# A graph attention kernel whose first 140 pairs of edge groups use one range of 128 nodes per pair

### What does this kernel compute?

```python
q = (x @ Wq + bq); k = (x @ Wk + bk); v = (x @ Wv + bv); e = edge_attr @ We
k_e = k[src] + e
v_e = v[src] + e
alpha = einsum('ehd,ehd->eh', q[dst], k_e) / sqrt(16)
a = exp(alpha - m[dst])                      # m: maximum over the edges of a node
out = segment_sum(a / z[dst] * v_e, dst)     # z: sum of a over the edges of a node
x_r = x @ Wskip + bskip
beta = sigmoid(concat([out, x_r, out - x_r]) @ Wbeta)
out = layernorm(beta * x_r + (1 - beta) * out) * gamma + beta_ln
return layernorm(x + (x + relu(out)))
```

### What was edited?

The number of ranges (called windows in the new code) goes from 392 to 252: one for each of the first 140 pairs, two for each of the 56 others. In a wide pair one load brings 128 query rows for all 1024 edges, the eight matmuls of the sums add into one bank, one eviction and one store follow. The edges' distances are taken from the pair's first node. The join at the end has 126 partitions with 2 rows each in place of 98 with 4, and one unit of output in place of two.

```diff
-FP = PAIRS // 2
-FK = GROUPS // FP
+WIDE = 140
+WINDOWS = WIDE + 2 * (PAIRS - WIDE)
+REAL_WINDOWS = WINDOWS - 1
+FK = 2
+FP = WINDOWS // FK
...
-ALL_UNITS = UNITS + 2
+ALL_UNITS = UNITS + FK // 2
...
+def parts(q):
+    return 1 if q < WIDE else 2
...
             def load_queries(q):
-                nodes = [window(2 * q + u) for u in range(2)]
+                nodes = [window(2 * q + u) for u in range(parts(q))]
                 if q >= 2:
                     sp.wait_ge(q_ok, 2 * q - 2)
                     sp.sem_inc(store_free, 1)
-                for u in range(2):
+                for u in range(parts(q)):
                     sp.dma_start(q_win[:, 2 * (q % 2) + u, :], q_tab[bass.ds(nodes[u], P), :]
...
-                        if 2 * q - 7 < REAL_GROUPS:
-                            store(2 * q - 7)
+                        if parts(q - 4) == 2 and q - 4 < PAIRS - 1:
+                            store(q - 4, 1)
...
+            def node_sums(q, par, first_use=False):
+                wide = parts(q) == 1
+                queries_and_skips(q)
+                if wide:
+                    turns(q)
+                for u in range(2):
+                    if u and not wide:
+                        turns(q)
+                    pe.wait_ge(hoten_ok, 2 * q + u + 1)
+                    if u == 0:
+                        pe.wait_ge(denom_ok, q + 1)
+                        pe.wait_ge(wv_ok, 2 * q + 2)
+                    if not first_use and not (wide and u):
+                        pe.wait_ge(sums_ok, done_by(q - 1, u))
+                    for t in range(TILES_G):
+                        mm = pe.matmul(sum_ps[1 if wide else u][:, 0:AC], hot_en[:, 2 * par + u, t, :], wv[:, 2 * par + u, t, :],
+                                       start=(t == 0 and not (wide and u)), stop=(t == TILES_G - 1 and not (wide and u == 0)))
+                    if u or not wide:
+                        mm.then_inc(sum_ok, 1)
...
+            def sums_out(q, par, i=None):
+                for u in range(parts(q)):
+                    act.wait_ge(sum_ok, before(q) + u + 1)
+                    if i is not None:
+                        act.wait_ge(sums_st, 16 * done_by(q - 2, u))
+                        act.wait_ge(rows_st[par], 16 * i)
+                    act.copy(sums[:, 2 * par + u, :], sum_ps[u if parts(q) == 2 else 1][:, 0:AC]).then_inc(sums_ok, 1)
```

More of the change, by code:

```diff
@@ L46 @@
 PAIR = TILES_Q * P
-FP = PAIRS // 2
-FK = GROUPS // FP
+WIDE = 140
[3 more added lines that the diff above has]
+FP = WINDOWS // FK
+HALF = PAIRS // 2
+EDGE_ROWS = 9
 BLOCK = 4
@@ L77, with before, done_by @@
 STEPS = PAIRS + 22
+def parts(q):
+    return 1 if q < WIDE else 2
+def before(q):
+    return min(q, WIDE) + 2 * max(0, q - WIDE)
+def done_by(q, u):
+    return before(q) + min(u + 1, parts(q))
 def plan():
@@ L92, in plan @@
                 p0 += p0 % 2
-            ready.append(min(REAL_GROUPS, 2 * p0 - 8))
+            ready.append(min(REAL_WINDOWS, before(min(p0 - 4, PAIRS))))
         else:
@@ L102, in plan @@
     last = max(max(steps) for steps in at.values())
-    assert last < STEPS and max(ready) == REAL_GROUPS == GROUPS - 1
+    assert last < STEPS and max(ready) == REAL_WINDOWS
     return at, ready
@@ L176, in build @@
         neg_rel = sb("neg_rel", [P, TILES])
[L177 to L180, removed]
+        first = sb("first", [1, WINDOWS])
+        first_b = sb("first_b", [P, WINDOWS])
+        rel_rows = sb("rel_rows", [HALF, 2 * PAIR], BF16)
+        bad = sb("bad", [P, 5])
         bad_all = sb("bad_all", [P, 1])
@@ L206, in build @@
         ends = sb("ends", [P, 2])
[L209 to L212, removed]
+        edge_i = sb("edge_i", [FP, EDGE_ROWS, FK], I32)
+        edge_f = sb("edge_f", [FP, EDGE_ROWS, FK])
+        highs = sb("highs", [HALF, 4])
+        over = sb("over", [HALF, 4])
+        gaps = sb("gaps", [FP, 2, FK])
         unit_end = sb("unit_end", [FP, 1])
@@ L217, in build @@
         pair_id = sb("pair_id", [FP, PAIRS])
[L218 to L223, removed]
+        own = sb("own", [FP, FK, PAIRS])
+        own_junk = sb("own_junk", [FP, FK, PAIRS])
+        alike = sb("alike", [FP, FK, WINDOWS])
+        lower = sb("lower", [FP, FK, WINDOWS])
+        negs = sb("negs", [FP, 2 * FK])
+        scales = sb("scales", [FP, 2 * FK])
         firsts = prod[0:FP, :, :].rearrange("p s e -> p (s e)")[:, 0:FK * AC].rearrange("p (k c) -> p k c", k=FK)
@@ L250, in build @@
         g_put = sb("g_put", [P, 1], I32)
-        dst_rows = logit[0:PAIRS // 2, 0:2 * PAIR].bitcast(I32)
-        dst_rows_f = logit[0:PAIRS // 2, 2 * PAIR:4 * PAIR]
+        dst_rows = logit[0:HALF, 0:2 * PAIR].bitcast(I32)
+        dst_rows_f = logit[0:HALF, 2 * PAIR:4 * PAIR]
+        group_base = edge_f[0:HALF, 5:7, :].rearrange("p a k -> p (a k)")
+        group_next = edge_f[0:HALF, 7:9, :].rearrange("p a k -> p (a k)")
         carve = [0]
@@ L462, in kve_count, with windows_loaded, evicted @@
             return 3 * (g // 2) + 2 + g % 2
+        def windows_loaded(q):
+            return 16 * sum(parts(p) for p in range(q % 2, q + 1, 2))
+        def evicted(q, u):
+            return done_by(q, u) if q < PAIRS else WINDOWS
         def real_tiles(g):
@@ L568, in load_queries, with store @@
                     sp.sem_inc(store_free, 1)
-                for u in range(2):
+                for u in range(parts(q)):
                     sp.dma_start(q_win[:, 2 * (q % 2) + u, :], q_tab[bass.ds(nodes[u], P), :]
                                  ).then_inc(qw_ld[q % 2], 16)
[L573 to L576, removed]
+            def store(q, u):
+                w = before(q) + u
+                w0 = window(2 * q + u)
+                if w:
+                    sp.wait_ge(sums_st, 16 * w)
                 else:
@@ L579, in store @@
                 sp.sem_inc(store_free, 1)
-                sp.wait_ge(sums_ok, g + 1)
-                sp.dma_start(later_rows[bass.ds(w0, KEPT), :], sums[1:1 + KEPT, g % 4, :]).then_inc(sums_st, 16)
+                sp.wait_ge(sums_ok, w + 1)
+                sp.dma_start(later_rows[bass.ds(w0, KEPT), :], sums[1:1 + KEPT, 2 * (q % 2) + u, :]).then_inc(sums_st, 16)
             def store_first(q):
                 par = q % 2
[L585 to L588, removed]
+                n = parts(q)
+                if q == PAIRS - 1:
+                    sp.wait_ge(sums_ok, WINDOWS)
+                sp.dma_start(first_tab[before(q):before(q) + n, :].rearrange("(one u) c -> one u c", one=1),
+                             sums[0:1, 2 * par:2 * par + n, :]).then_inc(rows_st[par], 16)
             def load_firsts():
@@ L629, in _ @@
                 held = []
-                last_loads = {PAIRS + 4: [u for u in range(UNITS) if ready[u] == REAL_GROUPS]}
+                last_loads = {PAIRS + 4: [u for u in range(UNITS) if ready[u] == REAL_WINDOWS]}
                 for q in range(2, STEPS):
@@ L634, in _ @@
                     if 4 <= q < PAIRS + 4:
-                        store(2 * q - 8)
+                        store(q - 4, 0)
                     if q - 5 in build:
@@ L759, in _ @@
                     ).then_inc(spot_ld, 16)
-                pool.wait_ge(sums_st, 16 * REAL_GROUPS)
+                pool.wait_ge(sums_st, 16 * REAL_WINDOWS)
                 for k in range(FK):
@@ L832, in _ @@
             pe.wait_ge(cast_ok, 1)
-            pe.matmul(max_ps[:, 0:GROUPS], ones_f[:, :], first[:, :], start=True, stop=True).then_inc(first_mm, 1)
+            pe.matmul(max_ps[:, 0:WINDOWS], ones_f[:, :], first[:, :], start=True, stop=True).then_inc(first_mm, 1)
             for r in range(5, TAB_ROUNDS):
@@ L860, in q_spread @@
                 if u == 0:
-                    pe.wait_ge(qw_ld[par], 32 * (i + 1))
+                    pe.wait_ge(qw_ld[par], windows_loaded(q))
                 pe.wait_ge(hotne_ok, g + 1)
@@ L901, in project @@
                     pe.wait_ge(spot_ev, u - UNITS + 1)
-                pe.wait_ge(sums_ok, min(2 * t - 3, GROUPS))
+                pe.wait_ge(sums_ok, evicted(t - 2, 0))
                 if u:
@@ L912, in turn_free @@
             def turn_free(t):
-                pe.wait_ge(sums_ok, min(2 * t - 2, GROUPS))
+                pe.wait_ge(sums_ok, evicted(t - 2, 1))
                 if seen["turn"]:
@@ L938, in turn_back @@
                 seen["back"] = u + 1
[L940 to L971, removed]
@@ new lines, in queries_and_skips, with turns @@
+            def queries_and_skips(q):
+                if seen["xr"]:
+                    pe.wait_ge(xr_ev, seen["xr"])
+                if seen["query"]:
+                    pe.wait_ge(qrow_ev, seen["query"])
+                for n in due("xr", q + 1):
+                    project(n, q + 1)
+                if q + 1 in build:
+                    if q:
+                        pe.wait_ge(sums_ok, done_by(q - 1, 0))
+                    make_queries(build[q + 1])
+            def turns(q):
+                if seen["turn"]:
```

(110 more changed lines are left out.)

27 lines of the change are left out of this document (13 added, 14 removed).

### Where does the old version spend its time?

The page is one execution under the profiler, slowest core; times in us unless marked ns, Lnnn a source line. Parts: engine busy times, 40 slices in busy tenths (PEclk is TensorE's granted clock), DMA queues, the critical chain, the costliest instruction groups (busy, mean ns, idle before and its releaser), DMA issues. The chain is left out here.

```text
span 2519.3 us, 40995 instructions
## 1 busy us (share of the span) xinstructions
PE 1708.5 (68%) x10469; PEld 1574.6 (63%) x10469; DVE 1751.9 (70%) x3119; ACT 1141.5 (45%) x3611; POOL 1499.6 (60%) x1586
## 2 busy tenths in 40 slices
PE   7567767776666766667667676667666667666764
PEld 5466666666665666666666566666666666656653
DVE  6566666666666666666776677777777777777885
ACT  0134434344444444444544444455455454554556
POOL 0466666666666666666666666666666666666641
PEclk9787888888888788888788878887888777888885
DMA  9656666666656665666566656666666666666651
GB/s 311 216 168 195 195 199 199 188 200 197 194 174 179 186 181 175 184 184 182 175 184 184 185 176 188 182 193 181 181 189 190 186 185 184 197 182 182 194 152 46
DMA packets 298194, 467.49 MB, mean 186 GB/s; under 512 B 49766, under 2 KB 192826, under 8 KB 297862
## 3 DMA queue, kind: packets, MB, share of 16 engines
q1 hardware_dynamic: 222552, 259.24, 33.1%
q0 software_dynamic: 75408, 205.58, 28.9%
HBM read 413.96 MB, written 50.66 MB: 184 GB/s over the span
## 5 line engine op out<-in xcount | busy, mean ns | idle before, releaser
L744 POOL DMA_INDIRECT kv<-kv_tab,src_all x1498 | 1423.4, 950 | 743.1 <-issue 414.9
L969 PE MATMUL sum_ps<-wv,hot_en 128*128 128x136 f32 x3136 | 622.6, 351 | 301.9 <-issue 273.8
L969 PEld LDWEIGHTS sum_ps<-wv,hot_en 128*128 128x128 f32 x3136 | 548.5, 251 | 341.5 <-issue 334.0
L1437 DVE TENSOR_TENSOR kve<-kv,e_ps 128x768 f32<-128x768 f32 (+1 forms) x392 | 418.8, 1083 | 273.4 <-issue 263.1
L853 PE MATMUL e_ps<-we,ea 128*128 128x128 f32 x3136 | 512.8, 331 | 51.0 <-issue 39.1
L853 PEld LDWEIGHTS e_ps<-we,ea 128*128 128x128 f32 x3136 | 500.2, 248 | 68.0 <-issue 57.2
L1095 ACT ACTIVATE dist_en<-iota_n,neg_rel 128x128 bf16<-128x128 f32 x1568 | 497.9, 392 | 44.6 <-issue 44.6
L866 PE MATMUL q_ps<-q_win,hot_ne 128*128 128x128 f32 x3136 | 419.6, 290 | 104.6 <-DMA q_win<-q_tab 69.0
L866 PEld LDWEIGHTS q_ps<-q_win,hot_ne 128*128 128x128 f32 x3136 | 394.1, 204 | 121.2 <-DMA q_win<-q_tab 82.1
L1496 DVE TENSOR_TENSOR hot_ne<-row_b,wt_ps 128x1024 f32<-128x1024 bf16 x196 | 239.1, 1220 | 205.5 <-DMA row_b<-rel_row 122.2
L1119 ACT ACTIVATE wt_ps<-logit,used_b 128x64 f32<-128x64 f32 x196 | 61.8, 315 | 618.1 <-issue 594.2
(11 more groups left out here) (144 smaller groups left out, 1125.7 us busy)
## 6 DMA issues: line engine op xcount, KB each, us to landing
ea<-eaT SPq DMA_DIRECT2D x196, 512.0 KB
row_b<-rel_row SPq DMA_DIRECT2D x196, 256.0 KB
q_win<-q_tab SPq DMA_DIRECT2D x392, 64.0 KB
kv<-kv_tab,src_all POOLq DMA_INDIRECT x1498
sum_tab<-sums SPq DMA_DIRECT2D x391, 59.5 KB
kv_tab<-tab_buf SPq DMA_DIRECT2D x33, 384.0 KB, 3.7
logit<-sum_tab SPq DMA_DIRECT2D x49, 136.0 KB
xt_buf<-xT SPq DMA_DIRECT2D x33, 192.0 KB, 4.4
```

The source lines that it names most:

```text
L744: pool.indirect_dma_start(out=head_rows(q) if u == t == 0 else kv[:, s, t, :], out_offset=None, in_=kv_tab[:, :], in_offset=bass.IndirectO ...
L969: mm = pe.matmul(sum_ps[u][:, 0:AC], hot_en[:, s, t, :], wv[:, s, t, :], start=(t == 0), stop=(t == TILES_G - 1))
L1437: dve.tensor_tensor(kve[:, s, a:TILES_G, :, :], kv[:, s, a:TILES_G, :].rearrange("p t (a c) -> p t a c", a=2), e4[:, a:TILES_G, :, :].to_b ...
```

### How long did it take before?

| | |
|---|---|
| time, median of 3 | 2524.42 us |
| the profiled execution's own time | 2521.1 us |
| its span | 2519.3 us |
| TensorE matmul busy | 1708.5 us (68%) |
| VectorE busy | 1751.9 us (70%) |
| ScalarE busy | 1141.5 us (45%) |
| GpSimd busy | 1499.6 us (60%) |
| moved by DMA | 467.49 MB, 186 GB/s |
| stores of sums, loads of queries | 391 and 392 |

### What was expected?

GpSimd was taken to come closest to setting the pace: 10.0 us of gathers plus a pause in 11.9 us a pair. Half of 270 us, 135 us, and about 5 us of a shorter end gave 2385 us, between 2285 and 2495 us.

### What happened to the run time?

The edit cost 1509.0% of the run time.

| | before | after |
|---|---|---|
| time, median of 10 | 2523.9 us | 40622.99 us |
| range | 2521.7 to 2529.44 us | 40616.52 to 40624.55 us |
| profiled execution, its span | 2521.1, 2519.3 us | span 40625.6 us |

The ratio is 16.0902, with a 95% interval of 16.0745 to 16.1059. This is no slower version of the same work: another program ran. The kernel holds two ways of computing the result and chooses between them on the device. The setup writes a value `flag`, one if the sorted edges fit the grouped way (the 196 pairs); otherwise every engine goes to a general loop over 1568 tiles of 128 edges, which reads and writes the sums and maxima of its nodes in DRAM tile by tile.

The account below looks back on a forecast made before the run.

Parts of the forecast that it names:

- gathers, edge loads, matmuls and VectorE's work stay: In a wide pair, the work the change leaves as it was; only SyncE's line and one ScalarE eviction get shorter.
- The way to the other side: Wide pairs: transposes ahead of both blocks of sums, one bank; some 50 TensorE waits of 1.27 us unhidden, 2588 us; slower 0.07.
- the pause before them: GpSimd before a pair's first gather: 2.3 us waiting for the queries' spread of two pairs earlier.
- half of the pause: Of at best 1.9 us in each of 140 pairs, 270 us, half is taken as gained: 135 us.
- a shorter end: After the pairs, one unit of output less: about 5 us gained.
- GpSimd comes closest to setting the pace: In a pair of 11.9 us, eight gathers of 0.95 us plus 0.31 us of issue cost 10.0 us.
- SyncE's line: Serial queue where q_tab rows wait behind stores of sums, 6.4 us between stores; a wide pair frees several entries.
- this line feeds GpSimd's pause: The spread ending GpSimd's 2.3 us pause waits for q_tab rows, issued by SyncE behind the stores of sums.

### Why was the prediction wrong?

The forecast was 2385 us, with 2285 to 2495 us as range. The measured time is 40622.99 us, 16.09 times that of before.

**The main cause.** The changed kernel did not run the stage that the change speeds up. Its join at the end spans 126 partitions in place of 98, and a guard in the setup compares the end of output unit p, 256 * p + 255, with a filler of 25344 on every one of them. From partition 99 on the end is larger (25599, up to 32255), the flag becomes zero, and all engines go to a general loop of 1568 tiles at 24.9 us each. With the filler raised to 50688, and nothing else touched, the changed kernel took 2469.44 us; the kernel before with the filler lowered to 12672 took 40605.59 us. Both directions show it.

**The step that failed** is one that the forecast never took: "gathers, edge loads, matmuls and VectorE's work stay" supposed that the 196 pairs of edge groups run at all. It put the general loop at nothing without a reason, and it measured 38,099 us more than before. The forecast costed the stage and did not follow the new number of partitions into the other expressions that hold it. The partition count, the filler and the unit's end all stood in the code, and the product 126 * 256 against 2 * 12672 would have decided it without a trace.

**The way to the other side** was named as waits of TensorE for transposes, 2588 us. It had nothing to do with the outcome, and a range between 2285 and 2495 us left no room for a run of the general loop.

**The mechanism, in the stage that was meant.** The forecast said that GpSimd's eight gathers of keys and values and the pause before them pace a pair, that this pause ends when TensorE has spread the query rows of two pairs earlier over their edges, and that these rows come sooner once SyncE has one store and one load less in line; half of the pause, 135 us, and 5 us of a shorter end were counted as won. With the filler raised the time is 0.9902 of before, some 25 us less.
- That GpSimd comes closest to setting the pace was right. With one of eight gathers left out of 138 wide pairs the ratio fell from 0.9902 to 0.9144, 191 us of 2522 us, where 138 * (0.95 + 0.31) = 174 us had been worked out. With half of the sums' matmuls left out of the wide pairs it was 0.9867, 0.35% lower, where less than 0.97 was expected if TensorE set the pace.
- That SyncE's line would come free was right: TensorE's wait for query rows fell from 69.0 to 6.4 us, and SyncE itself waited 830.7 us at the edge loads. But 69.0 us was all that TensorE's matmuls had waited for these rows by the profile of before, half of what was counted as won; that number stood in the trace ahead of the forecast.
- That this line feeds GpSimd's pause was wrong, and this step lost the gain. The pause went from 2.28 to 2.11 us, and in the pairs with two ranges, which the change leaves as they were, from 2.32 to 2.17 us, so most of that is the faster chip of the second trace. The pause does hang on the count of spread queries, since without that wait these pauses vanished. But while the spread's shown end moved from 3.4 to 4.4 us ahead of the end of the last gather in front of the pause, the count came no earlier. The wide pairs gained about 9 us in place of 135 us (an estimate that takes the chip's part out by the pairs that did not change).
- The shorter end was under-sized: 12 us in place of 5 us, more than the wide pairs gave.

**What the pause follows instead.** The spread that a pair's first gather waits for, the last gather ahead of the pause, and that first gather, with the filler raised:
```profile
707.50 3.13 PE L894 MATMUL q_ps<-q_win,hot_ne 128*128 128x128 f32 x16
...
714.91 0.95 POOL L772 DMA_INDIRECT kv<-kv_tab,src_all  x1 [0.30 <-issue]
717.98 0.95 POOL L772 DMA_INDIRECT kv<-kv_tab,src_all  x1 [2.12 <-remote]
```
The spread's shown end is 710.63 us, and the gather's 715.86 us; by the trace's semaphore events the count that let GpSimd go on came at 717.72 us. Over the pairs 6 to 139 this count came 1.82 us (median, standard deviation 0.07 us) after the end of the last gather, while its distance from the spread's shown end was 6.2 us with a deviation of 0.9 us. In the kernel before it came 2.04 us after the last gather, with one gather less 1.83 us, with half of the sums' matmuls 1.88 us. Those two runs moved the spread against the gathers, from 3.0 us ahead of the last gather's end to 6.0 us, and the count stayed with the gathers. So the pause has a nearly fixed length behind the last gather, which is why a faster feed of query rows could not shorten it. What holds the count back until the gathers have stopped is not shown. Taking the wait out made the kernel slower, 1.146 of before: the pause could not be had back in this way.

A record of TensorE is not proof of when its count arrived. In the kernel with the filler raised, the matmul of the running maximum began at 700.30 us (L908), while ScalarE's copy of it began only at 705.94 us after 7.49 us of waiting (L1145):
```profile
700.30 0.38 PE L908 MATMUL max_ps<-neg_max,ones_f 1*128 1x1 f32 x2
...
705.94 0.16 ACT L1145 COPY used_b<-max_ps 128x4 f32<-128x4 f32 x1 [7.49 <-remote]
```
The Trainium skill, "Perfetto Trace Analysis", section "Summary: the profiler window per engine type", says that TensorE's profiled interval closes at an estimated end, with the actual end and the semaphore's way outside of it; these two rows, 5.3 us apart from the shown end to the copy, agree with that, but do not tell which part of the gap is which. By the semaphore events the count came at 705.92 us, so the time passed ahead of the count and not behind it.

### What carries over to other kernels?

When a change alters a count (partitions, blocks, ranges), look up every expression that holds the count, fillers and guards above all, before costing anything; a kernel with a fallback has two times, and here they lie a factor of 16 apart. If a measured time is far outside all terms of the sum, ask first which lines of code ran: instruction counts and the branch's own instruction answer it. And before a pause in front of the pacing engine is counted as won by a faster feeder, read what its consumer waited for that feeder in all, here 69.0 us; then leave out a unit of work on each suspected engine and see which one moves the time.

### What did the runs show of the hardware?

- A gather of 128 rows on GpSimd costs 0.95 us and 0.30 us until the next one, in all variants of the grouped stage; the number of gathers moved the time where TensorE's matmuls did not.
- TensorE's count that releases the gathers came 1.8 to 2.0 us after the last gather's end in four kernels, whatever the spread's shown end. Why is open.
- TensorE's records crawl in most of the pairs looked at: in the kernel with the filler raised successive matmuls of one group, without a wait between them in the program, came 0.7 or 1.4 us apart, where 16 of them took 2.02 us elsewhere.
```profile
700.88 2.02 PE L1005 MATMUL sum_ps<-wv,hot_en 128*128 128x136 f32 x16
...
712.60 0.28 PE L1005 MATMUL sum_ps<-wv,hot_en 128*128 128x136 f32 x1 [0.39 <-issue]
713.32 0.37 PE L1005 MATMUL sum_ps<-wv,hot_en 128*128 128x136 f32 x1 [0.44 <-issue]
714.03 0.37 PE L1005 MATMUL sum_ps<-wv,hot_en 128*128 128x136 f32 x1 [0.35 <-issue]
715.43 0.28 PE L1005 MATMUL sum_ps<-wv,hot_en 128*128 128x136 f32 x1 [1.03 <-issue]
```
The granted clock from 712.4 to 717.6 us was 0.92, mostly the higher level, so the lower clock is not the reason. VectorE and SyncE began again at 717.6 us, as the crawl ended, 1.7 us after the end of the pair's last gather (715.86 us). What causes it stays open, and no run was made for it.
- The general loop ran at a granted clock of 0.53, mostly 1.2 GHz, with TensorE idle for 8801.6 us in front of one line alone.
